# Group norm, attention and projection on one core: evenly filled steps, and the fp16 hi copies made by GpSimd

## The chip, the cores and the metric

The program runs on one core of a Trainium2 chip. The metric is the device time of one execution in microseconds (us); lower is better. Engines are called by their profile names: PE (TensorE; PEld is its weight loads), DVE (VectorE), ACT (ScalarE), POOL (GpSimd), SP (SyncE, which here issues every DMA).

## The reference

For 16 images of 512 channels x 1024 places, in fp32:

```
xn  = groupnorm(x, 32 groups) * norm_g + norm_b
qkv = qkv_w @ xn + qkv_b                    # 1536 x 512
w   = softmax((q*s)^T (k*s))                # 8 heads of 64 channels, 1024 x 1024 each, s = 64**-0.25
out = x + proj_w @ (w v, heads joined) + proj_b
```

## The kernel before

**Precision.** Each fp32 operand of a product is held as a sum of two fp16 tiles, hi (the rounded value) and lo (what is left). A product is three fp16 products: hi*hi, lo*hi, hi*lo. So every value that TensorE reads later is copied twice: once rounded to hi, once as value minus hi.

**Steps.** A batch (one image) is 64 steps. 16 steps belong to one pair of heads (1 to 4), two steps to one block of 128 queries. A first batch and a last batch are written out; the 14 between are one loop, with a jump on every engine at the end of step 63. In step t

- PE makes the scores of tile t+2 (6 matmuls, `score_tile`), transposes the probabilities of tile t into the PSUM tile `turned` (16 matmuls, `turn_tile`), may do one dense chunk, and adds blocks of the attention product of the half before (`attend`, 6 matmuls a block; 8 blocks make a half).
- DVE takes the row maximum of tile t+2 (`max_tile`) and then, when ACT has copied `turned` to fp16 hi (`turned_hi`), the two lo parts (`turned_lo`). PE may transpose tile t+1 only when both lo parts of tile t are done (semaphore `pT_lo`).
- ACT makes the two hi parts, the exponential of tile t+2 (`exp_tile`), and drains the dense chunk from its one PSUM bank.

Behind these, DVE has work that belongs to certain steps only: scaling and biasing half an attention result (t a multiple of 8), its hi copy one step later, the statistics of the next image, its normalisation, and the hi copies of queries, keys and values.

**Dense chunks.** 32 per batch, each 12 matmuls of 512 columns (or 48 of 128 for values): 6 for each of four pairs (q, k, v, two halves each, "q30" being the queries of pair 3, first half; pair 4 is the first pair of the next image), and 8 chunks "p" of the projection of the image before. Two tiny products "g" make the group means and variances. `dense_schedule` says in which step each stands. In a step pair without a dense chunk, each step attends one block; otherwise the odd step attends two. In the schedule before, pairs 1 to 3 take every even step of their first 12, four projection chunks stand in odd steps (17, 21, 23, 29) beside a filled even one, and the even steps 44, 50, 54 and 60 are empty.

**Split of a chunk.** ACT drains the bank into one of two fp32 buffers `qkv32`. In the step after the chunk, DVE writes hi (`qkv_split_hi`, L653), then POOL writes lo (`qkv_split_lo`, L763). When lo is done (`qkv_lo`), ACT may reuse the buffer and SP swaps the halves of q and k between partitions by DMA (`swap_q`, `swap_k`, two DMAs each); `score_tile` of the first tile of a pair waits for both swaps.

**SP's queue** is in program order with waits: every eighth step it stores the reciprocal row sums, waits for that store, and loads them back spread over partitions (`spread_rows`, L897 and L901).

Of the kernel before, what the change touches and what calls it, by code (L numbers as in the profile page):

```python
# [26 lines left out]
F16 = mybir.dt.float16  # L27
# [4 lines left out]
P = 128  # L32
# [7 lines left out]
STATS_STEPS = [1, 3, 5, 7, 9, 11, 13, 15]  # L40
NORMALISE_STEPS = [40, 41, 42, 43, 46, 47, 48, 49]
X_STEPS = [0, 0, 0, 0, 2, 4, 6, 8, 10, 12, 14, 16, 42, 43, 44, 45]
X_BUFS = 4

# [14 lines left out]
def dense_schedule():  # L59

    steps = {1: [0, 2, 4, 6, 8, 10], 2: [16, 18, 20, 22, 24, 26], 3: [32, 34, 36, 38, 40, 42], 4: [46, 48, 52, 56, 58, 62]}
    out = [(t, kind, pair, part) for pair in steps for t, (kind, part) in zip(steps[pair], QKV)]
    out += [(t, "p", 0, part) for part, t in enumerate([12, 14, 17, 21, 23, 28, 29, 30])]  # L70
    out += [(t, "g", 0, part) for part, t in enumerate([25, 31])]
    return sorted(out)


def attention_block(nc, x, norm_g, norm_b, qkv_wT, qkv_b, proj_wT, proj_b, out):
# [32 lines left out]
    with ExitStack() as ctx:  # L108
# [28 lines left out]
        att_first = sb("att_first", [P, 2, S], F16)  # L137
        resid = sb("resid", [P, 2, HALF])
        out_sb = sb("out_sb", [P, 2, HALF])
        ident = sb("ident", [P, P])  # L140
        group_mean = sb("group_mean", [P, P])
# [98 lines left out]
        def proj_place(b, part):  # L240

            if is_batch(b, B):

                return part % CT, part // CT * HALF
            return part // 2, part % 2 * HALF
# [12 lines left out]
        def _(pe):  # L258
# [16 lines left out]
            def dense_chunk(b, chunk, bank):  # L275
# [16 lines left out]
                elif kind == "p":  # L292
                    o, n0 = proj_place(b, part)
                    if part == 0:

                        pe.wait_ge(att_lo, HB * B - 1 if is_batch(b, B) else HB * b)
                        pe.wait_ge(att_moved, 16 * b)
                        pe.wait_ge(w_ready, len(W_PARTS) + 1)
                    if is_batch(b, B) and part == CT:
                        pe.wait_ge(att_lo, HB * B)  # L300
# [137 lines left out]
        def _(act):  # L438
            def drain_dense(b, number, chunk, bank=dense):
# [6 lines left out]
                if kind == "p":  # L446
                    o, _ = proj_place(b, part)
# [52 lines left out]
            def batch(b, first, final):  # L500
                for t in range(TB):
# [9 lines left out]
                    if not final and t - 1 in NORMALISE_STEPS:  # L511
                        n = NORMALISE_STEPS.index(t - 1)
# [39 lines left out]
        def _(dve):  # L552
# [28 lines left out]
            def gn_affine(b, number):  # L581

                n0 = 20 * b + 20
                dve.wait_ge(dense_done, number + 1)
                nc.vector.tensor_scalar(g_var[:, :], dense[:, 0:CT], EPS, None, ALU.add)\
                    .then_inc(gn_done, 1)
                dve.wait_ge(rstd_ready, b + 2)
# [37 lines left out]
            def att_split_hi(b, half, att_read=0):  # L625

                pair, n0 = half // 2, half % 2 * HALF
                dve.wait_ge(att_biased, HB * b + half + 1)
                if half == 0 and begun(count := 16 * b):
# [3 lines left out]
                dst = att_first[:, 0, n0:n0 + HALF] if pair == 0 else att[:, 0, pair, n0:n0 + HALF]  # L633
                nc.vector.tensor_copy(dst, att32[:, :]).then_inc(att_hi, 1)

            def qkv_split_hi(b, chunk):
                _, kind, pair, part = chunk
                n = QKV.index((kind, part))
                dve.wait_ge(qkv_full, 24 * b + 6 * pair + n + 1)
                if kind == "v":  # L640

                    if begun(count := HB * b + 2 * pair - 2):
                        dve.wait_ge(att_done, count)
                    full = qkv32[:, n % 2, :].rearrange("p (s c) -> p s c", c=P)
                    hi = v_sb[:, pair % 2, 4 * part:4 * part + 4, 0, :]
                else:

                    nat = q_nat if kind == "q" else k_nat
                    if begun(count := TB * b + NT * (pair - 1)):

                        dve.wait_ge(scores_ready, count)
                    full, hi = qkv32[:, n % 2, :], nat[:, pair % 2, 0, part * HALF:(part + 1) * HALF]
                nc.vector.tensor_copy(hi, full).then_inc(qkv_hi, 1)  # L653
# [17 lines left out]
            def batch(b, first, final):  # L671
                for t in range(TB):
# [15 lines left out]
                    if t % 8 in (0, 1) and not (first and t < 16):  # L688
# [3 lines left out]
                        elif t == 33 and not first:  # L692
                            att_split_hi(b, 2, dense_base(b) + place_of(first, final, "p", 0, 7) + 1)
# [5 lines left out]
                    if not final and t in NORMALISE_STEPS:  # L699
                        normalise(b, NORMALISE_STEPS.index(t))  # L700
# [7 lines left out]
                    for i, chunk in dense_of(first, final):  # L708
                        if chunk[0] == t and chunk[1] == "g":
                            (gn_mean, gn_affine)[chunk[3]](b, dense_base(b) + i)  # L710
# [18 lines left out]
            gn_affine(-1, 1)  # L729
# [4 lines left out]
            for i, chunk in enumerate(BEFORE[2:]):  # L734
                qkv_split_hi(-1, chunk)
                if i < 3:
# [238 lines left out]
```

## Time and profile before

| | |
|---|---|
| median of 3 runs | 3725.39 us (3723.11 to 3725.49) |
| the profiled execution's own time | 3720.82 us |
| its span in the profile | 3719.1 us |
| PE busy | 3526.2 us, 95% |
| DVE, ACT, POOL busy | 2979.6 (80%), 2684.8 (72%), 928.6 (25%) |
| granted TensorE clock | 0.998 of full speed |

A "busy" TensorE counts matmuls whose ends are modelled and which overlap, so its small pauses are read in the timeline: there the start of each step is the start of its first scores matmul, and `[0.59 <-DVE pT L603]` behind an instruction says that its engine stood idle for 0.59 us before it and what ended that.

### The profile page before, as it was taken

Reading aid. Unit: us, or ns where it says so; the run is one execution under the profiler, and the core shown is the slowest. Engines: PE = TensorE matmul, PEld = TensorE weight load, DVE = VectorE, ACT = ScalarE, POOL = GpSimd, SP = SyncE. Lnnn points to the kernel's source line nnn. Section 1 sums busy time; section 2 is a strip of 40 time slices with the busy share of each in tenths; the row PEclk is TensorE's granted clock in tenths of the full one; section 3 lists DMA queues with packets and bytes.
Section 4 is the critical chain, followed back from the end, with each engine's and each line's share of the span. In section 5 each row is a group of like instructions: output and inputs, shape, how many; then the busy total and the mean of one; then the engine's idle time right before and its main releaser. Section 6 shows DMA issues by size and latency. Waiting matters only on the chain.

```text
span 3719.1 us, 104030 instructions
## 1 busy us (share of the span) xinstructions
PE 3526.2 (95%) x39616; PEld 1953.3 (53%) x39616; DVE 2979.6 (80%) x4423; ACT 2684.8 (72%) x4873; POOL 928.6 (25%) x794
## 2 busy tenths in 40 slices
PE   6999999999999999999999999999999999999998
PEld 3555555455555555555555555555555555555553
DVE  7887887878878788787878878788787887878875
ACT  5776776767777677776767767677677776767765
POOL 3122322222222222222222222222222312223121
PEclk9999999999999999999999999999999999999999
DMA  3112122131221212212121121212212122121121
GB/s 111 41 47 80 56 72 62 50 84 47 73 67 53 84 41 76 69 51 80 50 76 58 56 75 53 78 53 56 76 52 81 50 70 67 49 80 53 41 64 58
DMA packets 181658, 236.43 MB, mean 64 GB/s; under 512 B 18304, under 2 KB 104320, under 8 KB 181120
## 3 DMA queue, kind: packets, MB, share of 16 engines
q1 hardware_dynamic: 181120, 229.20, 21.0%
q8 instruction: 345, 5.65, 0.6%
q14 instruction: 193, 1.58, 0.1%
HBM read 136.33 MB, written 34.08 MB: 46 GB/s over the span
## 4 chain that ended last, share of the span: by engine, by line
PE 73%; DVE 14%; issue 8%; ACT 3%; POOL 1%; DVEq 0%; DMA 0%; POOLq 0%; SPq 0%; ACTq 0%
PE dense L262 32%; PE scores L326 14%; PE att_acc L336 13%; PE turned L348 13%; DVE pT L603 7%; DVE neg_max L596 2%; ACT pT L492 2%; DVE x_in L661 1%; PE dense L355 1%; POOL out_sb L781 0%; DVE dev L575 0%; ACT probs L481 0%; DVE dev L577 0%; POOL rstd L787 0%; PE scores L262 0%
## 5 line engine op out<-in xcount | busy, mean ns | idle before, releaser
L596 DVE TENSOR_REDUCE neg_max<-scores 128x1 f32<-128x1024 f32 x1024 | 1248.0, 1219 | 560.0 <-PE scores L326 550.1
L492 ACT ACTIVATE pT<-turned 128x512 f16<-128x512 f32 x2048 | 1111.4, 594 | 636.0 <-PE turned L348 630.9
L603 DVE TENSOR_TENSOR pT<-turned,pT 128x512 f16<-128x512 f32 x2048 | 1308.9, 681 | 54.6 <-ACT pT L492 53.7
L481 ACT ACTIVATE probs<-scores,neg_max 128x1024 f32<-128x1024 f32 x1024 | 1144.3, 1117 | 133.3 <-DVE neg_max L596 128.3
L348 PEld LDWEIGHTS turned<-ident,probs 64*128 64x128 f32 x16384 | 652.5, 139 | 429.3 <-issue 331.3
L326 PE MATMUL scores<-k_nat,q_nat 64*128 64x512 f16 x3072 | 838.1, 380 | 34.4 <-issue 30.0
L326 PE MATMUL scores<-k_swap,q_swap 64*128 64x512 f16 x3072 | 838.1, 380 | 0.0
L348 PE MATMUL turned<-ident,probs 64*128 64x64 f32 x16384 | 697.6, 224 | 131.6 <-DVE pT L603 129.5
L336 PE MATMUL att_acc<-pT,v_sb 128*64 128x512 f16 x6144 | 775.2, 384 | 0.0
L262 PE MATMUL dense<-xn,w_qkv 128*128 128x512 f16 x3048 | 705.7, 381 | 0.0
L262 PEld LDWEIGHTS dense<-xn,w_qkv 128*128 128x128 f16 x3048 | 278.7, 98 | 320.3 <-issue 5.5
L336 PEld LDWEIGHTS att_acc<-pT,v_sb 128*64 128x64 f16 x6144 | 298.3, 109 | 255.1 <-issue 26.1
L763 POOL TENSOR_TENSOR q_nat<-qkv,q_nat 128x512 f16<-128x512 f32 x128 | 153.1, 1196 | 914.4 <-DVE q_nat L653 914.4
L262 PE MATMUL dense<-w_qkv,xn 128*128 128x128 f16 x6096 | 362.4, 219 | 0.0
L326 PEld LDWEIGHTS scores<-k_nat,q_nat 64*128 64x128 f16 x3072 | 209.9, 94 | 267.9 <-issue 190.0
L262 PEld LDWEIGHTS dense<-w_qkv,xn 128*128 128x128 f16 x6096 | 340.7, 98 | 8.5
L262 PE MATMUL dense<-att,w_proj 128*128 128x512 f16 x1488 | 342.7, 380 | 0.0
L763 POOL TENSOR_TENSOR v_sb<-qkv,v_sb 128x512 f16<-128x512 f32 x128 | 155.2, 1213 | 730.5 <-DVE v_sb L653 730.5
L326 PEld LDWEIGHTS scores<-k_swap,q_swap 64*128 64x128 f16 x3072 | 209.9, 94 | 236.2 <-ACT probs L481 102.1
L763 POOL TENSOR_TENSOR k_nat<-qkv,k_nat 128x512 f16<-128x512 f32 x128 | 151.8, 1186 | 709.4 <-DVE k_nat L653 709.4
L781 POOL TENSOR_TENSOR out_sb<-out_sb,resid 128x512 f32<-128x512 f32 x128 | 162.2, 1268 | 279.9 <-ACT out_sb L450 279.2
L262 PEld LDWEIGHTS dense<-att,w_proj 128*128 128x128 f16 x1488 | 135.8, 98 | 155.4
(65 smaller groups left out, 1726.5 us busy)
## 6 DMA issues: line engine op xcount, KB each, us to landing
x_in<-x SPq DMA_DIRECT2D x240, 256.0 KB, 3.0
q_swap<-q_nat SPq DMA_DIRECT2D x128, 256.0 KB, 3.5
recip_rows<-recip_dram SPq DMA_DIRECT2D x256, 128.0 KB, 2.9
resid<-x SPq DMA_DIRECT2D x128, 256.0 KB, 3.1
out<-out_sb SPq DMA_DIRECT2D x128, 256.0 KB, 2.2
k_swap<-k_nat SPq DMA_DIRECT2D x128, 128.0 KB, 2.4
att<-att_first SPq DMA_DIRECT2D x16, 512.0 KB, 3.1
pT<-qkv_wT SPq DMA_DIRECT2D x3, 768.0 KB, 7.8
```

Of the source, the lines that this page charges most:

```text
L262: last = nc.tensor.matmul(dst, w(i), r(k), start=n == 0 and j == 0, stop=n == count - 1 and j == 2)
L326: last = nc.tensor.matmul(scores[:, t % 2, bank * HALF:(bank + 1) * HALF], q[rows, buf, i, q0:q0 + P], keys, start=j == 0, stop=j == 2)
L336: last = nc.tensor.matmul(att_acc[head * HD:(head + 1) * HD, :], v_sb[:, buf, s, i, head * HD:(head + 1) * HD], pT[:, half % 2, k, s, head ...
L348: last = nc.tensor.transpose(turned[:, bank, s * HD:(s + 1) * HD], probs[rows, t % 2, s * P:(s + 1) * P], ident[rows, rows])
L355: nc.tensor.transpose(dense[0:8, 0:P], recip[:, :], ident[:, :]).then_inc(rows_turned, 1)
L481: nc.scalar.activation(probs[:, t % 2, :], scores[:, t % 2, :], ACT.Exp, bias=neg_max[:, t % 4:t % 4 + 1], accum_out=row_sum[:, t // 8 % 2 ...
L492: nc.scalar.activation(pT[:, t // 8 % 2, 0, :, t % 2, q0:q0 + HD], turned[:, bank, :].rearrange("p (s q) -> p s q", q=HD), ACT.Copy).then_ ...
L596: nc.vector.tensor_reduce(neg_max[:, t % 4:t % 4 + 1], scores[:, t % 2, :], AX.X, ALU.max, negate=True).then_inc(max_ready, 1)
L603: split = nc.vector.tensor_tensor(part[1], turned[:, bank, :].rearrange("p (s q) -> p s q", q=HD), part[0], ALU.subtract)
L661: nc.vector.tensor_scalar(x_of(b, n), x_of(b, n), xn_scale[:, c:c + 1], xn_shift[:, c:c + 1], ALU.mult, ALU.add).then_inc(x_normal, 1)
L763: nc.gpsimd.tensor_tensor(lo, full, hi, ALU.subtract).then_inc(qkv_lo, 1)
L781: nc.gpsimd.tensor_tensor(out_sb[:, part % 2, :], out_sb[:, part % 2, :], resid[:, part % 2, :], ALU.add)\
```

## The change

1. `dense_schedule`: every even step has exactly one chunk. Projection chunks 0 to 3 stand in steps 6, 10, 12, 14, chunks 4 to 7 in 44, 46, 48, 50; g in 21 and 25.
2. The hi copies of q, k and v move from DVE to POOL, as an addition of a tile of zeros; POOL writes hi and lo of a chunk one after the other, in program order two steps behind the chunk (one for the second key half).
3. DVE's other work moves to even steps: statistics, normalisation, and the hi copy of an attention half (two steps after its scaling, not one). The group norm's last small operations are parted: the variance at 25, scale and shift at 26.
4. The projection's chunks 0 to 3 take the first 512 places, 4 to 7 the rest. So of the attention result two other halves (1 and 3) must wait in a spare tile, and SP moves them at step 53, in two DMAs, not one at 33.
5. Steps for ACT's hi copies of the normalised image (`XN_HI_STEPS`) and the loads of x are listed anew.

```diff
-STATS_STEPS = [1, 3, 5, 7, 9, 11, 13, 15]
-NORMALISE_STEPS = [40, 41, 42, 43, 46, 47, 48, 49]
+STATS_STEPS = [2, 4, 6, 8, 10, 12, 14, 16]
+NORMALISE_STEPS = [34, 36, 38, 40, 46, 48, 50, 50]
+XN_HI_STEPS = [42, 44, 45, 46, 48, 50, 51, 52]
...
+    return sorted([(2 * n, *chunk) for n, chunk in enumerate(order)] + [(21, "g", 0, 0), (25, "g", 0, 1)])
+
+def split_step(chunk):
+    at, kind, _, part = chunk
+    return at + 1 if (kind, part) == ("k", 1) else at + 2
...
+        def att_place(half, i):
+            pair, n0 = half // 2, half % 2 * HALF
+            return att_spare[:, i, pair, :] if half in (1, 3) else att[:, i, pair, n0:n0 + HALF]
...
-                    if t % 8 in (0, 1) and not (first and t < 16):
+                    if t % 8 in (0, 2) and not (first and t < 16):
...
-                    for i, chunk in dense_of(first, final):
-                        if chunk[0] + 1 == t and chunk[1] in "qkv":
-                            qkv_split_hi(b, chunk)
...
+                    if not final and t == AFFINE_STEP:
+                        gn_affine(b)
...
         @block.gpsimd
         def _(pool):
+            def qkv_split_hi(b, chunk):
...
+                    full, zero, hi = qkv32[:, n % 2, :], zeros[:, :], nat[:, pair % 2, 0, part * HALF:(part + 1) * HALF]
+                nc.gpsimd.tensor_tensor(hi, full, zero, ALU.add).then_inc(qkv_hi, 1)
...
-                        if at + 2 == t and kind in "qk" and part == 1:
+                        if kind in "qk" and part == 1 and split_step(chunk) + 1 == t:
                             (swap_q if kind == "q" else swap_k)(b, pair)
...
-                    if t == 33:
-                        move_first(b, first, final)
+                    if t == 53:
+                        move_spare(b, first, final)
```

What this does to the order, at three places (line numbers of the changed kernel differ from those of the profile by 5 to 15).

PE in the loop, steps 44 and 45, before: two transposes (`turned`) with one attended block each (`att_acc x6`).

```order
991 L348 MATMUL turned<-ident,probs 128x64 x16
992 L336 MATMUL att_acc<-pT,v_sb 64x512 x6
...
1000 L348 MATMUL turned<-ident,probs 128x64 x16
1001 L336 MATMUL att_acc<-pT,v_sb 64x512 x6
1002 L360 REGISTER_ALU
```

The same two steps in the changed kernel:

```order
983 L355 MATMUL turned<-ident,probs 128x64 x16
984 L307 REGISTER_ALU
985 L269 MATMUL dense<-att,w_proj 128x512 x12
...
993 L355 MATMUL turned<-ident,probs 128x64 x16
994 L343 MATMUL att_acc<-pT,v_sb 64x512 x12
```

Projection chunk 4 came in from step 23, and both blocks are attended in the odd step.

DVE in step 25 before: behind the lo parts stand the hi copy of an attention half, the hi copy of a value chunk, and the first group of small group norm operations.

```order
458 L603 TENSOR_TENSOR pT<-turned,pT 128x8x64
459 L634 CAST att_first<-att 128x512
460 L639 REGISTER_ALU
461 L653 CAST v_sb<-qkv 128x4x128
462 L572 ISA
463 L573 COPY g_mean<-dense 128x4
464 L574 REGISTER_ALU
465 L575 TENSOR_TENSOR dev<-mean_var,g_mean 128x4
466 L576 REGISTER_ALU
467 L577 TENSOR_TENSOR dev<-dev 128x4
```

DVE in step 26 of the changed kernel, and POOL's rows that belong to steps 25 and 26 there:

```order
422 L611 TENSOR_TENSOR pT<-turned,pT 128x8x64
423 L637 REGISTER_ALU
424 L641 CAST att_spare<-att 128x512
425 L595 REGISTER_ALU
426 L596 TENSOR_TENSOR xn_scale<-rstd,g_sb 128x4
427 L597 REGISTER_ALU
428 L598 TENSOR_TENSOR mean_scaled<-g_mean,xn_scale 128x4
429 L599 REGISTER_ALU
430 L600 TENSOR_TENSOR xn_shift<-b_sb,mean_scaled 128x4
431 L603 REGISTER_ALU
432 L604 TENSOR_REDUCE neg_max<-scores 128x1
```

```order
131 L791 ISA
132 L792 TENSOR_TENSOR rstd<-g_var,minus_half 128x4
133 L742 REGISTER_ALU
134 L756 TENSOR_TENSOR q_nat<-qkv,zeros 128x512
135 L769 TENSOR_TENSOR q_nat<-qkv,q_nat 128x512
136 L778 REGISTER_ALU
137 L779 TENSOR_TENSOR att_spare<-att,att_spare 128x512
```

The value chunk's hi copy left DVE; on POOL each chunk now has two rows (`<-qkv,zeros` is hi), and the inversion of the standard deviation (`rstd`) stands ahead of those of q21 (second query half of pair 2).

SP around steps 20 to 24 before: the key swap of pair 2 has a store and a load of the projection ahead of it.

```order
104 L857 DMA q_swap<-q_nat 64x2048 x2
105 L879 REGISTER_ALU
106 L880 DMA out<-out_sb 128x512
107 L874 ISA
108 L874 DMA resid<-x 128x512
109 L860 REGISTER_ALU
110 L864 DMA k_swap<-k_nat 64x2x512 x2
```

SP around steps 27 and 28 in the changed kernel:

```order
105 L865 REGISTER_ALU
106 L868 DMA q_swap<-q_nat 64x2048 x2
107 L907 REGISTER_ALU
108 L908 DMA recip_dram<-recip_turned 8x128
109 L909 REGISTER_ALU
110 L912 DMA recip_rows<-recip_dram 64x4x128 x2
111 L871 REGISTER_ALU
112 L875 DMA k_swap<-k_nat 64x2x512 x2
```

The key swap of pair 2 now stands behind the store and the two loads of the reciprocals, and it has moved from step 24 to 28, two steps ahead of its first reader instead of six; the same holds for pair 4 at step 60.

## Rows read from the trace of the kernel before

**Rows 1.** The page, part 1: busy time and share of each engine.
```profile
PE 3526.2 (95%) x39616; PEld 1953.3 (53%) x39616; DVE 2979.6 (80%) x4423; ACT 2684.8 (72%) x4873; POOL 928.6 (25%) x794
```

**Rows 2.** Busy time by stretch: span, each engine (instructions), granted clock, DMA.
```profile
1179.20:1233.50 54.30, 54.30 (x619) 30.52 (x620) 46.91 (x72) 40.26 (x73) 11.72 (x10) 1.00 0.26 75
1233.50:1299.96 66.46, 65.28 (x674) 35.65 (x672) 46.90 (x70) 43.66 (x79) 16.70 (x14) 1.00 0.25 73
1299.96:1354.20 54.24, 52.25 (x608) 29.13 (x608) 46.28 (x72) 41.88 (x78) 15.21 (x13) 1.00 0.20 60
1354.20:1407.91 53.71, 47.83 (x584) 26.69 (x583) 45.10 (x67) 41.45 (x77) 13.99 (x12) 1.00 0.16 47
...
46.06:262.57 216.51, 196.37 (x2333) 110.08 (x2333) 184.21 (x269) 163.57 (x297) 44.34 (x38) 0.99 0.18 51
262.57:3470.72 3208.15, 3078.53 (x34666) 1708.65 (x34665) 2592.64 (x3866) 2341.43 (x4257) 809.10 (x686) 1.00 0.22 64
3470.72:3719.10 248.38, 229.99 (x2463) 122.26 (x2461) 173.09 (x250) 162.74 (x297) 53.51 (x45) 1.00 0.19 56
```

**Rows 3.** Timeline, steps 1 to 3 of batch 5: start, us, engine, line, operation, [idle before].
```profile
1183.15 0.39 PE L326 MATMUL scores<-k_swap,q_swap 64*128 64x512 f16 x1
1184.02 1.22 DVE L596 TENSOR_REDUCE neg_max<-scores 128x1 f32<-128x1024 f32 x1 [0.20 <-PE scores L326]
1185.16 1.28 DVE L603 TENSOR_TENSOR pT<-turned,pT 128x512 f16<-128x512 f32 x2
1185.82 0.39 PE L326 MATMUL scores<-k_nat,q_nat 64*128 64x512 f16 x1
1186.58 0.71 PE L348 MATMUL turned<-ident,probs 64*128 64x64 f32 x16
1189.92 0.39 PE L326 MATMUL scores<-k_swap,q_swap 64*128 64x512 f16 x1
```

**Rows 4.** Timeline, steps 61 to 63 of batch 5 and the jump.
```profile
1399.80 0.71 PE L348 MATMUL turned<-ident,probs 64*128 64x64 f32 x16 [0.55 <-DVE pT L603]
...
1403.23 0.39 PE L326 MATMUL scores<-k_swap,q_swap 64*128 64x512 f16 x1
...
1407.91 0.38 PE L326 MATMUL scores<-k_nat,q_nat 64*128 64x512 f16 x1 [1.95 <-issue]
```

**Rows 5.** Timeline, steps 26 and 27 of batch 5.
```profile
1276.47 1.16 POOL L763 TENSOR_TENSOR v_sb<-qkv,v_sb 128x512 f16<-128x512 f32 x1 [7.26 <-DVE v_sb L653]
1276.50 1.15 DVE L575 TENSOR_TENSOR dev<-mean_var,g_mean 128x4 f32<-128x4 f32 x1
...
1277.68 1.08 DVE L577 TENSOR_TENSOR dev<-dev 128x4 f32<-128x4 f32 x1
...
1281.46 0.71 PE L348 MATMUL turned<-ident,probs 64*128 64x64 f32 x16 [1.19 <-DVE pT L603]
```

**Rows 6.** Timeline ahead of the first batch.
```profile
34.49 2.66 POOL L763 TENSOR_TENSOR q_nat<-qkv,q_nat 128x512 f16<-128x512 f32 x1 [2.03 <-DVE q_nat L653]
36.05 1.38 DVE L653 CAST k_nat<-qkv 128x512 f16<-128x512 f32 x1
```

**Rows 7.** Groups by line: busy us, mean ns of one, idle before.
```profile
L653 DVE CAST q_nat<-qkv 128x512 f16<-128x512 f32 x128 | 53.6, 419 | 2.0 <-ACT qkv L464 2.0
L567 DVE BATCH_NORM_AGGREGATE mean_var<-stats 128x2 f32<-128x12 f32 x64 | 12.8, 200 | 0.1
L464 ACT ACTIVATE qkv<-dense,qkvb_sb 128x512 f32<-128x512 f32 x128 | 88.1, 689 | 56.8 <-PE dense L262 56.2
```

**Rows 8.** One line, L603: duration in ns, minimum, median, maximum.
```profile
L603 DVE TENSOR_TENSOR pT<-turned,pT x2048: 635/682/693, 48.1 to 3686.6; 128x512 f16<-128x512 f32 x187
```

**Rows 9.** Timeline, step 4 of batch 5; then line L864, DMA from issue to landing.
```profile
1192.80 0.39 PE L326 MATMUL scores<-k_nat,q_nat 64*128 64x512 f16 x1
1194.86 1.25 SPq L901 DMA_DIRECT2D recip_rows<-recip_dram  x2
...
DMA to landing us min/median/max: 2.3/2.4/3.8
```

More of the change, by code:

```diff
@@ L59, in dense_schedule @@
 def dense_schedule():
[L68 to L72, printed above, removed]
+    order = [("q", 1, 0), ("k", 1, 0), ("q", 1, 1), ("p", 0, 0), ("k", 1, 1), ("p", 0, 1), ("p", 0, 2), ("p", 0, 3),
[3 rows of a table added]
+    return sorted([(2 * n, *chunk) for n, chunk in enumerate(order)] + [(21, "g", 0, 0), (25, "g", 0, 1)])
+def split_step(chunk):
+    at, kind, _, part = chunk
+    return at + 1 if (kind, part) == ("k", 1) else at + 2
 def attention_block(nc, x, norm_g, norm_b, qkv_wT, qkv_b, proj_wT, proj_b, out):
@@ L510, in batch @@
                             drain_dense(b, dense_base(b) + i, chunk)
-                    if not final and t - 1 in NORMALISE_STEPS:
-                        n = NORMALISE_STEPS.index(t - 1)
+                    if not final and t in XN_HI_STEPS:
+                        n = XN_HI_STEPS.index(t)
                         if n % CT == 0:
@@ L625, in att_split_hi @@
             def att_split_hi(b, half, att_read=0):
-                pair, n0 = half // 2, half % 2 * HALF
                 dve.wait_ge(att_biased, HB * b + half + 1)
-                if half == 0 and begun(count := 16 * b):
+                if half == 1 and begun(count := 32 * b):
                     dve.wait_ge(att_moved, count)
@@ L632, in att_split_hi @@
                     dve.wait_ge(dense_done, att_read)
[L633 to L653, printed above, removed]
+                nc.vector.tensor_copy(att_place(half, 0), att32[:, :]).then_inc(att_hi, 1)
             def normalise(b, n):
@@ L733, in _ @@
                     weights_lo(n // 2 - 1)
-            for i, chunk in enumerate(BEFORE[2:]):
-                qkv_split_hi(-1, chunk)
-                if i < 3:
-                    weights_lo(i + 3)
+            for i in range(3):
+                weights_lo(i + 3)
             max_tile(0, 0)
@@ L751, in _ @@
         def _(pool):
+            def qkv_split_hi(b, chunk):
+                _, kind, pair, part = chunk
+                n = QKV.index((kind, part))
+                pool.wait_ge(qkv_full, 24 * b + 6 * pair + n + 1)
+                if kind == "v":
+                    if begun(count := HB * b + 2 * pair - 2):
+                        pool.wait_ge(att_done, count)
+                    full, zero = (tile.rearrange("p (s c) -> p s c", c=P) for tile in (qkv32[:, n % 2, :], zeros[:, :]))
+                    hi = v_sb[:, pair % 2, 4 * part:4 * part + 4, 0, :]
+                else:
+                    nat = q_nat if kind == "q" else k_nat
+                    if begun(count := TB * b + NT * (pair - 1)):
+                        pool.wait_ge(scores_ready, count)
+                    full, zero, hi = qkv32[:, n % 2, :], zeros[:, :], nat[:, pair % 2, 0, part * HALF:(part + 1) * HALF]
+                nc.gpsimd.tensor_tensor(hi, full, zero, ALU.add).then_inc(qkv_hi, 1)
             def qkv_split_lo(b, chunk):
@@ L771, in att_split_lo @@
             def att_split_lo(b, half):
-                pair, n0 = half // 2, half % 2 * HALF
                 pool.wait_ge(att_hi, HB * b + half + 1)
-                hi, lo = ((att_first[:, i, n0:n0 + HALF] if pair == 0 else att[:, i, pair, n0:n0 + HALF]) for i in range(2))
-                nc.gpsimd.tensor_tensor(lo, att32[:, :], hi, ALU.subtract).then_inc(att_lo, 1)
+                nc.gpsimd.tensor_tensor(att_place(half, 1), att32[:, :], att_place(half, 0), ALU.subtract)\
+                    .then_inc(att_lo, 1)
             def add_residual(b, part):
@@ L790, in batch @@
                 for t in range(TB):
+                    if t == 0 and not first:
+                        qkv_split_hi(b - 1, DENSE[-1])
+                        qkv_split_lo(b - 1, DENSE[-1])
                     for i, chunk in dense_of(first, final):
-                        if chunk[0] + 1 == t and chunk[1] in "qkv":
+                        if chunk[1] in "qkv" and split_step(chunk) == t:
+                            qkv_split_hi(b, chunk)
                             qkv_split_lo(b, chunk)
@@ L798, in batch @@
                                 invert_std(b)
-                    if t % 8 == 1 and not (first and t < 16):
+                    if t % 8 == 2 and not (first and t < 16):
                         if t >= 16:
@@ L824, in _ @@
             for chunk in BEFORE[2:]:
+                qkv_split_hi(-1, chunk)
                 qkv_split_lo(-1, chunk)
```

63 lines of the change are left out of this document (34 added, 29 removed), and 3 rows, old and new, of the table order.

## The prediction

> **What bounds the kernel.** I read the engines' shares first: PE is busy 95% of the span, DVE 80%, ACT 72%, POOL 25% [rows 1]. That would leave little to win, so the second view is busy time by stretch, for the four quarters (16 steps each) of one loop batch [rows 2]. It shows that the quarters are unlike. The first quarter has 8 dense chunks, one in each even step, and takes 54.30 us with PE busy in all of it. The second has 12 chunks and takes 66.46, the third 7 chunks and 54.24, the fourth only 5 and still 53.71. PE stands idle 1.2, 2.0 and 5.9 us in the last three. A quarter with 5 chunks costs nearly what one with 8 costs: without a dense chunk a step pair does not become shorter by what the chunk takes.
>
> The timeline tells why. In steps 61 and 62 PE idles 0.55 us before the transposes, ended by DVE's lo parts [rows 4]. Without dense work the chain transposes, hi parts, lo parts, next transposes is what ends last, not PE. Full pairs are close to the same chain: in an odd step starting at 1183.15 the maximum starts 0.87 later, the lo parts end at 1186.44 and the next transposes start at 1186.58 [rows 3], 0.14 us after. So a full pair (4.10 us for its even step [rows 3], 2.67 for its odd one) is bound by PE and by DVE's odd step almost at once, and whatever delays DVE in an odd step is paid in full at the next transposes. In even steps DVE has room: with lo parts ending some 3.3 us into the step and the next maximum ready at 4.10 + 0.87 = 4.97, about 1.6 us.
>
> Last, at the jump of the loop PE idles "issue" [rows 4]: step 63 takes 1407.91 - 1403.23 = 4.68, against 2.67 for an odd step, so 2.0 us a batch.
>
> **The change, part by part.** *Even filling.* Every quarter now looks like the first: 8 chunks, one an even step. Four of them cost 4 x 54.30 = 217.2 us [rows 2]. To this come the two group products, which the first quarter lacks; I take 0.5 for both, about one pause like that of [rows 4] (0 if they hide; hardly more, since only attention waits behind them), and the jump, 2.0. The sum, 219.7, stands against 228.71 for this batch (the four quarters added). This part takes out 9.0 us a batch: the 9.1 us of idle PE less the 2.0 at the jump that stay, and 2 us that the crowded second quarter cost above its share.
>
> *hi copies to POOL.* DVE loses 24 copies of 0.42 us a batch [rows 7]. These stood at the end of odd steps, where they only delayed an even step's maximum, which has room, so I credit nothing for them. POOL gains 24 operations. An addition of two fp32 tiles with fp16 output is not in the trace; the nearest is the lo part, 1.16 [rows 5], and the highest POOL time seen is 2.66, while DVE works beside it [rows 6]. I take 1.16, the near one. A chunk then takes POOL 2.3 us in place of DVE's 0.4 and POOL's 1.2, from 0.8 us after the chunk's end (the drain by ACT takes 0.69 [rows 7]); lo is ready some 3.1 us after it. The next user of the buffer is two chunks (two pairs, 13.5 us) behind, attention on values much later, so no drain waits. It would cost if POOL took over 6.7 us a pair; even at 2.66 each it does not.
>
> *Group norm.* In step 26 before, two tiny DVE operations took 1.15 and 1.08 us while POOL worked, and PE idled 1.19 us for it [rows 5]; that is part of the 9.0. In step 21 now, POOL is through with its chunk (0.8 + 2.3 = 3.1 us into the odd step) when DVE gets to them at 3.3. But a new meeting is made at step 26. `rstd` waits for the variance at the end of step 25, so POOL's two rows for q21 come behind it. The variance is there about 0.5 us into step 26, `rstd` taken like another POOL operation ends near 1.6, so hi and lo end at 3.9. DVE's hi copy of the attention half wants to start at 3.3. The trace shows such a copy at 1.38 in place of 0.42 when POOL is at work [rows 6], so it waits 0.6; then POOL's lo part of that half starts between the three scale and shift operations and holds them 1.1 us more, as `dev` was held [rows 5]. DVE is done at about 5.8, not 4.97, 0.8 late; step 27 (with the row transposition, like the step from 1189.92 to 1192.80, 2.88 against 2.67 [rows 3, 9]) has 0.2 to spare. I take 0.5 us a batch, between 0 and 1.2.
>
> *DVE's other work in even steps.* It fits in 1.6 us everywhere. The exception is the aggregates: with statistics on even steps they fall on odd ones (5, 9, 13, 17), between maximum and lo parts, 0.20 each [rows 7]. Starts overlap the end of the operation before (1185.16 against 1184.02 + 1.22 [rows 3]) by 0.1, so 4 x 0.1 = 0.4; between 0 and 0.8. For tight spots that no row prices (scale, bias, reciprocal and statistics in one step at 8 and 16; six steps where ACT copies the normalised image ahead of the hi parts) I take 0.6, between 0 and two pauses like those of [rows 4], 1.1.
>
> *SP.* The key swaps of pairs 2 and 4 now wait behind the reciprocals at steps 28 and 60. The two loads there end their issue at 1196.11, 3.3 us into their step [rows 9]. Two swap issues follow, at 0.6 each like those loads; the second starts at about 4.1 and lands 2.4 later, at 6.5 [rows 9]. The reader's step starts 4.1 + 2.67 = 6.8 after. With the longest landing seen, 3.8 [rows 9], it is 1.1 late. I take 0.3 a batch for both, between 0 and 2.2. The spare tile's move at 53 and the other moved loads have many steps of room.
>
> Sum for this batch: 219.7 + 0.4 + 0.5 + 0.6 + 0.3 = 221.5, against 228.71: 7.2 us less. The 14 middle batches (3208.15, 229.2 each, with some longer jumps that stay [rows 2]) lose 14 x 7.2 = 101. The first batch (216.51 [rows 2]) has no projection chunks; it has as many empty pairs as before, so it loses only the 2 us or so of group norm stalls. In the last, the second quarter sheds its four odd chunks, 66.46 - 1.2 - 54.8 = 10.5, and four later pairs are filled, at (54.30 - 51.7) / 3 = 0.9 each if priced by the fourth quarter without its jump [rows 2], some 3.5; I take 5 of the 7 that remain, as its empty pairs carry no normalisation that a chunk could hide. Together 108. The profiled execution took 3720.82, so 3613; the runs' median lies 4.6 above it, so 3617.
>
> **A rule that speaks against it.** DVE operations on SBUF last as long as the POOL operation beside them [rows 5, 6], while the lo parts, which read PSUM, stay within 635 to 693 ns over all 2048 [rows 8]. The Trainium skill, page "SBUF — State Buffer", section "Who interferes with whom", says that GpSimd shares a port pair with VectorE, that casts and operations with two SBUF inputs need it too, and that whoever starts first keeps the other out for a whole instruction. By that rule each meeting costs a full POOL operation, so step 26 would cost 1.2 and the sum would be 222.2; by the times above, in which the copy comes late into POOL's second row and step 27 has room, it is 221.5.
>
> **Rivals.**
> - *Nothing sticks* (0.19): swaps land in time, step 26 and the tight spots hide. 219.7 a batch, 9.0 less; 14 x 9.0 + 7 = 133, so 3592 by the median. For it: the first quarter's full pairs show no idle PE. Against: the chain is 0.14 us from binding.
> - *The swaps come late, or step 26 costs all of its 0.8 and more* (0.14): 2.2 for the swaps and 1.2 for step 26 in place of 0.3 and 0.5 is 2.6 more a batch, 3617 + 36 = 3653. For it: 0.3 us of room. Against: the median landing fits.
> - *POOL and DVE shut each other out everywhere* (0.04). POOL's work grows by 24 x 1.16 a batch, and DVE's attention copies and biases sit in 16 even steps. If POOL's hi and lo ran there, each such step would wait up to 1.15 + 1.08 as in [rows 5]; with a mean of 1.6, less 0.5 of room that is left there, 16 x 1.1 = 17.6 a batch, against 7.2 won: 3725 + 14 x 10.4 = 3871. It decides from 0.45 us lost at each of the 16. Against it: by the times above, POOL's pair runs from 0.8 to 3.1 us after an even step's end, until 0.4 us into the next, and DVE's copies start at 3.3 there; they miss each other by nearly 3 us except at step 26. The Trainium skill's "Perfetto Trace Analysis", "Optimizing Scalar/DVE Operations", speaks for this rival: moving work between VectorE and GpSimd may not help since they share the port.
> - *No change* (0.03): the step pair is held by something that the first quarter does not show, such as PE waiting for POOL's later lo parts, and takes the 9.0 back: 3725.
>
> The forecast has 0.60.
>
> **How the numbers follow.** This kernel's measurement can tell about 0.2%, 7 us. Faster: 0.60 + 0.19 + 0.14 = 0.93; same 0.03; slower 0.04. The range takes in the first two rivals with both ends of the unknown costs: 3582 (nothing sticks, and DVE's lighter load gives 10 us) to 3664 (the second rival's 3653, and 0.8 more a batch, 11 us, for tight spots at 1.1 and aggregates at 0.7).
>
> **What would show it.** In the profile after, four quarters of a loop batch should be alike, 54 to 55.5 us, the last with 2 us for the jump; PE's pauses before transposes, released by DVE's lo parts, should be left only at step 28 of each batch, about 0.5. POOL's hi should take about 1.2 and POOL be busy near 1375 us (928.6 + 384 x 1.16); DVE's copies stay at 0.42 except at step 26. Wrong would be: PE's first scores of steps 30 and 62 waiting for the key swap by 1 us or more, DVE copies or biases stretched to 1 us in many steps, or quarters that differ by more than 2 us.

## The result: 60 us faster, where 108 were forecast

The changed kernel takes 3664.83 us (3663.4 to 3670.43) against 3724.7 (3723.11 to 3725.49) for the kernel before on the same chip: a ratio of 0.9843 [0.9826, 0.986]. It is 1.6% faster, and faster was forecast, but the time lies 48 us above the 3617 and 0.8 above the end of the range. The profiled execution took 3663.92 with a span of 3662.0.

The page of the kernel after, part 1 (answers to [rows 1]):

```profile
PE 3525.5 (96%) x39616; PEld 1971.1 (54%) x39616; DVE 2879.5 (79%) x4039; ACT 2666.2 (73%) x4873; POOL 1411.1 (39%) x1179
```

Busy time by stretch of the kernel after, columns as in [rows 2]: first the four quarters of one middle batch, then the whole, cut into the start, the first batch, the 14 of the loop, and the last batch with its tail.

```profile
1616.11:1672.01 55.90, 55.84 (x547) 27.93 (x548) 45.64 (x66) 39.75 (x73) 17.06 (x14) 0.97 0.29 87
1672.01:1729.03 57.02, 55.11 (x697) 34.38 (x696) 45.63 (x68) 40.38 (x75) 21.97 (x19) 1.00 0.14 39
1729.03:1783.49 54.46, 54.46 (x621) 30.42 (x620) 44.06 (x63) 42.47 (x79) 24.24 (x21) 1.00 0.19 55
1783.49:1841.75 58.26, 54.48 (x620) 30.52 (x619) 43.67 (x61) 43.33 (x80) 24.42 (x21) 1.00 0.26 79
...
0.00:49.50 49.50, 21.98 (x160) 12.42 (x160) 26.70 (x36) 17.02 (x24) 32.22 (x32) 0.94 0.47 150
49.50:272.20 222.70, 200.71 (x2331) 112.77 (x2332) 177.94 (x247) 162.84 (x297) 75.16 (x63) 0.96 0.17 49
272.20:3415.30 3143.10, 3071.16 (x34666) 1722.35 (x34664) 2506.61 (x3529) 2323.99 (x4257) 1227.51 (x1023) 1.00 0.22 65
3415.30:3662.00 246.70, 231.66 (x2463) 123.61 (x2461) 168.20 (x231) 162.33 (x297) 76.21 (x63) 0.98 0.19 57
```

The reader sees first that the even filling did what it says: the third quarter takes 54.46 with PE busy in all of it, like the first quarter of [rows 2]. Each of the others has a loss of its own. The first, 55.90, is the only one with a granted clock below 1.00. In the second and the fourth PE stands idle 1.9 and 3.8 us, of which the jump explains two.

Against [rows 2], the 14 middle batches give back 65 us where 101 were forecast (224.5 each where 221.95 were); the first batch takes 6.2 more (2 less were forecast), the last 1.7 less (5), and the start 3.5 more (nothing). These four differences, 36 + 8 + 3 + 3.5, are the 51 us by which the trace misses the sum.

The mean of each step over the middle batches names the places. Full pairs take 4.11 and 2.67, as in [rows 3], wherever nothing below is said. The exceptions are odd steps with the row transposition (2.87), even steps behind a longer odd step (3.94 to 4.04), and steps 16, 40 and 42 (4.20, as steps 8, 10, 40 and 42 in the kernel before). The losses, each a mean over the 14 middle batches:

| place | forecast loss, us a batch | in the trace |
|---|---|---|
| step 63, the jump | 2.0 | 2.07 (2.23 at each of the 13 jumps) |
| odd steps with a group product (21, 25) | 0.5 | 0.6 (2.98 each), 0.3 after what steps 22 and 26 give back (3.94, not 4.11) |
| step 28, behind the meeting at 26 | 0.5 | 1.8 (5.81) |
| steps 29 and 61, behind the key swaps | 0.3 | 1.4 (3.14 and 3.58), 1.1 after what steps 30 and 62 give back |
| aggregates | 0.4 | 0.3 |
| tight spots | 0.6 | 0.3 (step 52 alone) |
| step 0, behind the jump | none | 1.0 (4.98 against 3.95) |

**Step 28.** Timeline of DVE and POOL in step 26 and 27 of batch 7 (its step 26 starts at 1706.63, step 28 at 1713.45), then PE's transposes of step 28; columns as in [rows 3].

```profile
1707.09 1.02 POOL L792 TENSOR_TENSOR rstd<-g_var,minus_half 128x4 f32<-128x4 f32 x1 [6.76 <-DVE g_var L590]
1708.08 1.27 POOL L756 TENSOR_TENSOR q_nat<-qkv,zeros 128x512 f16<-128x512 f32 x1
1709.42 1.16 POOL L769 TENSOR_TENSOR q_nat<-qkv,q_nat 128x512 f16<-128x512 f32 x1
1709.83 1.03 DVE L641 CAST att_spare<-att 128x512 f16<-128x512 f32 x1
1710.94 1.16 POOL L779 TENSOR_TENSOR att_spare<-att,att_spare 128x512 f16<-128x512 f32 x1 [0.36 <-DVE att_spare L641]
1710.97 1.15 DVE L598 TENSOR_TENSOR mean_scaled<-g_mean,xn_scale 128x4 f32<-128x4 f32 x1
1712.06 1.27 POOL L756 TENSOR_TENSOR k_nat<-qkv,zeros 128x512 f16<-128x512 f32 x1
1712.15 1.19 DVE L600 TENSOR_TENSOR xn_shift<-b_sb,mean_scaled 128x4 f32<-128x4 f32 x1
1713.27 1.21 DVE L604 TENSOR_REDUCE neg_max<-scores 128x1 f32<-128x1024 f32 x1
...
1715.83 0.71 PE L355 MATMUL turned<-ident,probs 64*128 64x64 f32 x16 [1.56 <-DVE pT L611]
```

Three DVE operations are held by the POOL operation beside them: the copy ends 0.28 us behind q21's lo part, `mean_scaled` ends with the spare half's lo part, `xn_shift` with the hi copy of k21. (`xn_scale`, not shown, fits in between and takes 0.15.) The maximum starts 6.64 us into step 26, where the prediction said 5.8.

**The hi copies.** Groups by line of the kernel after (busy, mean ns, idle before): a hi copy, a lo part, the residual addition, and DVE's copy of the spare halves, of which one a batch is the stretched one above.

```profile
L756 POOL TENSOR_TENSOR q_nat<-qkv,zeros 128x512 f16<-128x512 f32 x128 | 162.5, 1270 | 466.4 <-ACT qkv L471 466.4
L786 POOL TENSOR_TENSOR out_sb<-out_sb,resid 128x512 f32<-128x512 f32 x128 | 162.4, 1269 | 505.7 <-ACT out_sb L457 501.4 <-PE scores L333 4.3
L769 POOL TENSOR_TENSOR q_nat<-qkv,q_nat 128x512 f16<-128x512 f32 x128 | 149.6, 1169 | 10.0
L641 DVE CAST att_spare<-att 128x512 f16<-128x512 f32 x32 | 22.5, 704 | 0.0
```

**The key swap.** SP's queue in step 60 of batch 7 (it starts at 1824.67) and the first scores of step 62.

```profile
1825.49 0.29 SPq L908 DMA_DIRECT2D recip_dram<-recip_turned  x1
1826.73 2.35 SPq L912 DMA_DIRECT2D recip_rows<-recip_dram  x2
1829.19 1.25 SPq L875 DMA_DIRECT2D k_swap<-k_nat  x2
...
1832.58 0.37 PE L333 MATMUL scores<-k_nat,q_nat 64*128 64x512 f16 x1 [1.14 <-DMA k_swap<-k_nat]
```

The two loads start 2.06 us into the step, as in [rows 9], but their issue lasts 2.35 in place of 1.25. In step 28 of the same batch the loads take 1.30, but the swap's own two issues 1.89.

**Step 0.** PE's first scores behind the jump, a dense chunk and the first scores of step 1, in turn from batch 7 to 8; then that step 0 as a stretch.

```profile
1841.75 0.43 PE L333 MATMUL scores<-k_nat,q_nat 64*128 64x512 f16 x1 [2.40 <-issue]
1843.84 3.51 PE L269 MATMUL dense<-xn,w_qkv 128*128 128x512 f16 x12
1847.28 0.39 PE L333 MATMUL scores<-k_swap,q_swap 64*128 64x512 f16 x1
...
1841.75:1847.28 5.53, 5.53 (x35) 2.70 (x36) 3.62 (x6) 2.18 (x4) 0.00 (x0) 0.69 0.03 7
```

PE is busy in all of it, and the step still takes 5.53: the granted clock stands at the lower of its two levels (1.2 and 2.4 GHz) for 3.4 us right behind the pause at the jump. That happens in 9 of the 13 turns behind a jump here; in the kernel before in 2 of 13.

### The profile page after: what moved, and what is told of

It reads as the page before. It is cut to its first block, busy times and chain, and to the rows that moved or that the text cites. A ratio compares the mean times of both kernels' runs of the same rounds, so it can differ in the third digit from the quotient of the medians.

```text
span 3662.0 us, 103729 instructions
## 1 busy us (share of the span) xinstructions
PE 3525.5 (96%) x39616; PEld 1971.1 (54%) x39616; DVE 2879.5 (79%) x4039; ACT 2666.2 (73%) x4873; POOL 1411.1 (39%) x1179
## 4 chain that ended last, share of the span: by engine, by line
PE 85%; DVE 4%; DMA 3%; issue 3%; SPq 2%; ACT 2%; POOL 0%; DVEq 0%; ACTq 0%; POOLq 0%
PE dense L269 34%; PE scores L333 19%; PE att_acc L343 16%; PE turned L355 14%; DMA k_swap<-k_nat 2%; DVE pT L611 1%; SPq L912 1%; DVE neg_max L604 1%; ACT probs L488 1%; DMA recip_dram<-recip_turned 1%; SPq L875 1%; ACT pT L499 1%; PE dense L362 1%; DVE mean_scaled L598 0%; DVE att_spare L641 0%
## 5 line engine op out<-in xcount | busy, mean ns | idle before, releaser
L355 PEld LDWEIGHTS turned<-ident,probs 64*128 64x128 f32 x16384 | 660.3, 139 | 331.2 <-issue 223.2
L343 PE MATMUL att_acc<-pT,v_sb 128*64 128x512 f16 x6144 | 765.7, 384 | 0.0
L269 PE MATMUL dense<-xn,w_qkv 128*128 128x512 f16 x3048 | 714.9, 385 | 3.2 <-ACT recip_turned L505 3.2
L786 POOL TENSOR_TENSOR out_sb<-out_sb,resid 128x512 f32<-128x512 f32 x128 | 162.4, 1269 | 505.7 <-ACT out_sb L457 501.4
L756 POOL TENSOR_TENSOR v_sb<-qkv,zeros 128x512 f16<-128x512 f32 x128 | 162.4, 1269 | 485.0 <-ACT qkv L471 483.8
L756 POOL TENSOR_TENSOR q_nat<-qkv,zeros 128x512 f16<-128x512 f32 x128 | 162.5, 1270 | 466.4 <-ACT qkv L471 466.4
L756 POOL TENSOR_TENSOR k_nat<-qkv,zeros 128x512 f16<-128x512 f32 x128 | 164.0, 1281 | 275.6 <-ACT qkv L471 273.2
```

Source lines behind the costliest of these rows:

```text
L269: last = nc.tensor.matmul(dst, w(i), r(k), start=n == 0 and j == 0, stop=n == count - 1 and j == 2)
L343: last = nc.tensor.matmul(att_acc[head * HD:(head + 1) * HD, :], v_sb[:, buf, s, i, head * HD:(head + 1) * HD], pT[:, half % 2, k, s, head ...
L355: last = nc.tensor.transpose(turned[:, bank, s * HD:(s + 1) * HD], probs[rows, t % 2, s * P:(s + 1) * P], ident[rows, rows])
L756: nc.gpsimd.tensor_tensor(hi, full, zero, ALU.add).then_inc(qkv_hi, 1)
L786: nc.gpsimd.tensor_tensor(out_sb[:, part % 2, :], out_sb[:, part % 2, :], resid[:, part % 2, :], ALU.add)\
```

## Experiments

Theory A: the losses are separate and each has its place and cause. Step 28 is the meeting of group norm, copy and POOL at 26; steps 29 and 61 are the swaps' place behind the reciprocals on SP's queue; step 0 is the clock that follows the pause of the jump; the hi copies on POOL are worth nothing. Theory B holds for each the nearest other cause, which its expectation names. The times are compared with the changed kernel's 3664.8; each ratio is to the kernel before.

### Scale and shift two steps later

```diff
-AFFINE_STEP = 26
+AFFINE_STEP = 28
```

> One edit to the changed kernel: scale and shift of the group norm go from step 26 to step 28. Theory A (in step 26 each of these small DVE operations waits for a whole POOL operation, 1.15 and 1.19 us): step 28 falls from 5.81 to 4.0 us, and the swap behind it comes earlier, so step 29 falls from 3.14 to 2.7 to 2.9; 15 batches x 2.1 = 31 us less, 3633. Rival B (the variance and rstd ahead of POOL's two rows of q21 make DVE late by the attention copy alone, 1.03 in place of 0.42): step 28 stays above 5.0 and the kernel above 3650.

Measured: 3631.89 us, ratio 0.9747 [0.9731, 0.9763], 33 less. PE's waits for DVE's lo parts (line, releaser, line: us in total, times, longest) in the kernel after and here:

```profile
PE turned L355 <- DVE pT L611: 50.2, 45, 2.3
```

```profile
PE turned L355 <- DVE pT L611: 26.8, 30, 2.3
```

One wait a batch is gone, and step 28 takes 4.03. In the trace the three small operations stand where POOL is idle:

```profile
1706.27 0.15 DVE L596 TENSOR_TENSOR xn_scale<-rstd,g_sb 128x4 f32<-128x4 f32 x1
1706.46 0.16 DVE L598 TENSOR_TENSOR mean_scaled<-g_mean,xn_scale 128x4 f32<-128x4 f32 x1
1706.65 0.16 DVE L600 TENSOR_TENSOR xn_shift<-b_sb,mean_scaled 128x4 f32<-128x4 f32 x1
...
1707.96 1.27 POOL L756 TENSOR_TENSOR v_sb<-qkv,zeros 128x512 f16<-128x512 f32 x1 [3.76 <-ACT qkv L471]
```

So the meeting is the cause. Step 29 stayed at 3.18, where A had 2.7 to 2.9, so the swap of pair 2 isn't late because step 28 is. Of the 33 us, 14 x 1.78 = 25 are step 28's; some 9 came from step 0, which ran at the lower clock in 3 turns, not 9.

### The swaps ahead of the reciprocals on SP's queue

```diff
-                    if t % 8 == 4 and not (first and t < 8):
-                        spread_rows(b, t // 8 - 1)
                     for i, chunk in dense_of(first, final):
                         at, kind, pair, part = chunk
                         if kind in "qk" and part == 1 and split_step(chunk) + 1 == t:
                             (swap_q if kind == "q" else swap_k)(b, pair)
+                    if t % 8 == 4 and not (first and t < 8):
+                        spread_rows(b, t // 8 - 1)
```

> One edit to the changed kernel: in a step that has both, SP issues the key swap ahead of the store and loads of the reciprocals (steps 28 and 60). Theory A (the swap lands late because it stands behind those DMAs): step 29 falls from 3.14 and step 61 from 3.58 to 2.67; 15 x 1.4 = 20 us less, 3644. Rival B (the swap is late because POOL's two rows make the lo part late, or because the DMA lands slowly): steps 29 and 61 stay over 3.0, and the time within 7 us of 3664.

Measured: 3644.76 us, ratio 0.9777 [0.976, 0.9794], 20 less. PE's waits for the key swap, in the kernel after and here:

```profile
PE scores L333 <- DMA k_swap<-k_nat: 24.0, 29, 4.5
```

```profile
PE scores L333 <- DMA k_swap<-k_nat: 4.5, 1, 4.5
```

Steps 29 and 61 take 2.67, and the one wait that is left is ahead of the first batch. The place in the queue is the cause. Steps 30 and 62 become 0.16 longer each, so a batch gains 1.1 and not 1.4 from it; the rest is step 0 again, at the lower clock in 6 turns.

### The loop written out

```diff
-            with engine.Fori(1, B - 1) as b:
+            for b in range(1, B - 1):
                 batch(b, False, False)
```

> One edit to the changed kernel: the 14 middle batches are written out in place of a loop. Theory A (the jump stops PE for 2.0 us, and in 10 of its 13 turns the granted clock falls to 1.2 GHz right behind it for 3.4 us, which costs step 0 1.6 us): step 63 falls to 2.67 and step 0 to 3.95 to 4.1 in every batch; 13 x 2.1 + 10 x 1.55 = 43 us less, 3621. Rival B (the clock falls for another reason, not the pause of the jump): only the 27 us of the pause are won, and as many steps at the lower clock are left, 3637. Rival C (code of that length is loaded as slowly in line as after a jump): within 7 us of 3664 or slower.

Measured: 3628.95 us, ratio 0.9739 [0.9723, 0.9756], 36 less. Step 63 is 2.66 in every batch, and step 0 4.11. In the 14 middle batches the clock falls once (in batch 12, behind PE's wait for the swap at step 30), where it fell 9 times. So the pause at the jump costs 2.07 a batch itself, and where the clock falls behind it about 1.6 more (5.54 against 3.95). A's mechanism holds. Its 43 us were 7 too many: it counted 10 falls, where the trace has 9; step 0 becomes 4.11, as behind any short odd step, not 3.95; step 29 waits 0.28 longer for its swap, and the aggregates cost 0.07 more each.

### The hi copies back on DVE

```diff
                     for i, chunk in dense_of(first, final):
+                        if chunk[0] + 1 == t and chunk[1] in "qkv":
+                            qkv_split_hi(b, chunk)
```

These lines stand in DVE's step, behind the lo parts; POOL writes lo only, as in the kernel before.

> One part of the change undone: the hi copies of q, k and v are made by DVE again, in the step after the chunk, behind the lo parts; the even filling and all else stay. Theory A (the filling makes the gain; hi on POOL gives nothing, since on DVE the copies only use room in even steps): not slower than 3664; step 26 loses one of its meetings, as POOL has only one row for q21 and k21, so step 28 falls from 5.81 to 4.5 to 5.2, and the start is 3 us shorter: 3640 to 3660. Rival B (DVE has no room left once every even step is full, so 24 copies of 0.42 delay the transposes): 0.2 to 0.4 us for each, 70 to 130 us slower, 3735 to 3795.

Measured: 3631.97 us, ratio 0.9742 [0.9726, 0.9759], 33 less. The groups of the copies (busy, mean ns, idle before):

```profile
L641 DVE CAST att_spare<-att 128x512 f16<-128x512 f32 x32 | 13.4, 418 | 0.0
L660 DVE CAST q_nat<-qkv 128x512 f16<-128x512 f32 x128 | 55.2, 431 | 1.5 <-ACT qkv L471 1.5
```

Step 28 takes 4.20. At step 26 POOL has one row for q21, not two, so DVE's copy keeps its 0.42 and only `mean_scaled` is held (1.15). The start is 3 us shorter. DVE with 24 more copies a batch loses only 0.25 at step 23. The time lies 8 us below A's range. Some 9 of the 33 us are step 0's, which ran at the lower clock in 3 turns, not 9; the other 24 lie within what A allowed. In this schedule, then, the hi copies on POOL cost time, through step 28 and the start.

### TensorE kept busy in the first batch

```diff
+                    if first and t in (6, 10, 12, 14):
...
+                        for c in range(CT):
+                            split_product(dense[:, :], lambda i: w_qkv[:, i, c, 0:P], lambda i: xn[:, i, c, 0:HALF], c, CT)
```

Twelve matmuls whose result nobody reads stand in the four steps of the first batch that have no projection chunk.

> The changed kernel with one addition: in the first batch, which has no projection chunks, PE makes 12 products that nobody reads in each of the steps 6, 10, 12 and 14. Theory A (the first batch lost 8 us because PE idles in those steps and its clock is then granted at 1.2 GHz: 10.2 us of it from 73.9 and 3.4 us from 94.3): the falls behind step 6 go, step 8 falls from 8.36 to 5.6 us, and although PE does more, the first batch falls from 222.7 to 214 to 218; 3657 to 3661 in all. Rival B (the clock falls for the slow start before step 6, or in another place): the falls stay and the four steps add 0.7 to 1.2 us each, 3667 to 3669.

Measured: 3662.28 us, ratio 0.9835 [0.9819, 0.9852]: no gain beyond the spread. In the kernel after the clock falls to 1.2 GHz at 43.1, 73.9 and 94.3; here the last two falls are gone and step 8 takes 5.62, not 8.36. But the first batch takes 230.0, not 222.7: the added work costs what the clock gives in its first quarter (59.0 against 57.8), the clock falls at 234.0 and 271.6 instead, and steps 29, 52 and 61 are longer. That the whole is no slower comes from elsewhere: the lower clock follows 4 jumps, not 9, and the tail has no fall before its very end. A had the place of the falls, not the gain.

### All three together, with the hi copies on either engine

The first three edits in one kernel; in the second, the hi copies on DVE as well.

> The changed kernel with three edits together: scale and shift at step 28, the key swap issued ahead of the reciprocals, the middle batches written out. Theory A (the three losses are separate): the gains measured alone add up, 33 + 20 + 36 = 89, less what the clock gave back twice (about 5): 3575 to 3585. Rival B (they share a cause, as a late step 28 made the swap late): 3595 or more.

> The same three edits, with the hi copies of q, k and v on DVE. Theory A (once scale and shift meet no POOL operation, it does not matter which engine makes the hi copies, but for 3 us at the start where POOL's longer chain delays the first swap): 3 us less than with hi on POOL, within 4. Rival B (hi on POOL has a price of its own in the steps): 8 us less or more. Rival C (DVE relieved of the copies is worth something once nothing else waits): 5 us slower than with hi on POOL or more.

Measured: 3578.19 us, ratio 0.9606 [0.959, 0.9622], with hi on POOL; 3581.3, ratio 0.9615 [0.9599, 0.9631], with hi on DVE. The three alone gave 33 + 20 + 36 = 89, together 87: they are separate. Once no meeting is left, the engine of the hi copies makes only 3 us of difference, hardly more than the spread of the runs, and in favour of POOL, where A had 3 in favour of DVE and C 5 or more in favour of POOL. In the trace POOL's kernel does start 2 us later, as A said, but DVE's loses 0.22 a batch at step 23 (2.89) and some 2 in its first batch, where the clock falls at step 52.

### Only the hi copies on POOL, in the kernel before

The schedule of before, with `qkv_split_hi` on POOL ahead of the lo part and nothing else changed.

> The kernel before with one part of the change alone: POOL makes the hi copies of q, k and v, in the step after the chunk, ahead of lo; the schedule stays. Theory A (the copies on DVE only used room that even steps have): within 15 us of 3725; the start 3 us longer, and step 27 up to 1 us shorter, since POOL is done earlier when dev and dev2 come. Rival B (POOL's two rows meet DVE's attention copies and normalisation, which stand at the end of odd steps there): 1 us in 16 or more steps, 3950. Rival C (DVE's load was what held the steps): 24 x 0.42 us a batch come back, 3570.

Measured: 3734.95 us, ratio 1.0032 [1.002, 1.0043], 10 us slower than before. Timeline of steps 49 to 51 of batch 5:

```profile
1364.87 1.28 POOL L746 TENSOR_TENSOR k_nat<-qkv,zeros 128x512 f16<-128x512 f32 x1
1365.49 0.94 DVE L635 CAST att<-att 128x512 f16<-128x512 f32 x1
1366.22 1.22 POOL L759 TENSOR_TENSOR k_nat<-qkv,k_nat 128x512 f16<-128x512 f32 x1
1366.36 1.37 DVE L643 TENSOR_SCALAR x_in<-x_in,xn_scale,xn_shift 128x512 f32<-128x512 f32 x1
...
1370.20 0.71 PE L349 MATMUL turned<-ident,probs 64*128 64x64 f32 x16 [2.24 <-DVE pT L604]
```

One meeting goes (step 27 falls from 4.27 to 3.13), another comes: here a copy of 0.42 takes 0.94 and a normalisation 1.37, and step 51 grows from 3.66 to 5.10. Behind this pause of PE the clock falls in 13 of the 14 batches, and step 52 grows from 4.51 to 4.99. About half of the 10 us is step 0, at the lower clock in 5 turns here and 2 in the kernel before; so the move itself costs some 5. The Trainium skill, page "Perfetto Trace Analysis", section "Optimizing Scalar/DVE Operations", says that moving work between GpSimd and VectorE might not help, as they share a read port. The runs agree: nothing won in the old schedule, 3 us in a schedule without meetings. So the gain of the changed kernel is the new schedule's. How much of it the filling gives, and how much DVE's other work moved to even steps, was not tried apart.

### The best version

The three edits, the aggregates one step later (in an even step), and hi on DVE ahead of the first batch alone.

```diff
-                    aggregate = not final and t - 1 in STATS_STEPS[1::2]
+                    aggregate = not final and t - 2 in STATS_STEPS[1::2]
```

> The kernel with the three edits and hi on POOL, with two more: the aggregates of the statistics go one step later, to even steps, and ahead of the loop DVE makes the hi copies (POOL in the loop). Theory A (an aggregate in an odd step stands in the way of the next transposes; POOL's longer chain delays the first swap by 3 us): steps 6, 10, 14 and 18 fall by 0.07 to 0.15 us each, 15 x 0.4 = 6, and the start by 2 to 3: 3569 to 3573. Rival B (the transposes there wait for something else): steps 6, 10, 14 and 18 stay, 3575 to 3577.

Measured: 3565.4 us (3564.9 to 3568.43), ratio 0.9577 [0.9561, 0.9593]: 159 us less than before and 99 less than the changed kernel. Steps 6, 10 and 14 take 4.11, not 4.25, and 18 takes 4.20, not 4.34, so an aggregate in an odd step costs 0.14 where PE has no other wait; the start is 2 us shorter, and in the last batch the clock falls only 2 us before the end. The two additions give 13 us where A had 5 to 9: the aggregates 7.8 (A: 6) and the start 2. Most of the rest comes because the clock is low for a shorter time in step 0 of the first batch and in the tail, which was not forecast. A stretch of 1000 us in its middle, then the same stretch of the kernel whose loop alone is written out:

```profile
2000.00:3000.00 1000.00, 999.61 (x11376) 562.13 (x11375) 809.89 (x1159) 758.07 (x1388) 397.78 (x331) 1.00 0.23 67
```

```profile
2000.00:3000.00 1000.00, 983.48 (x11116) 551.55 (x11115) 804.17 (x1134) 745.83 (x1368) 391.68 (x326) 1.00 0.23 67
```

PE idles 0.4 us in 1000 there, and 16.5 in the other.

## Why the prediction was right or wrong

The step that failed is the list of losses that the sum adds to four full quarters. Step 26 stood in it with 0.5 a batch and measured 1.8; the swaps stood with 0.3 and measured 1.1 after what the next steps give back; the lower clock behind the jump, 1.0 a batch, was not in it; aggregates and tight spots came 0.4 cheaper. That accounts for the 36 us of the middle batches to within 2. Outside the loop, the start (3.5) and the first batch's share of the same losses had no term at all. The filling itself came out as forecast.

- **Even filling: right.** Full pairs cost what [rows 3] show in every quarter, and PE's waits at steps 27, 33 and 45 to 62 that DVE's lo parts ended are gone. The jump's 2.0 and the group products' 0.5 measured 2.07 and 0.6 (0.3 after what the next steps give back). With the losses taken out, a middle batch of the best version takes 218.3, where four first quarters and the group products made 217.7.
- **Hi copies on POOL: no gain, as forecast, but a price that was set too low.** They were credited with nothing and charged only through step 26. The three comparisons of engines give from 33 us lost (9 of them the clock's; most of the rest is step 28 and the start) to 3 gained. They take 1.27 us, not 1.16: the nearest row was not the lo part but POOL's other addition of two fp32 tiles, the residual (L781 in the kernel before, L786 here). POOL is busy 1411 us, where 1375 were forecast.
- **Step 26: the mechanism was right, its size was not.** The copy is delayed by 0.6 (1.03 for 0.42), and an operation is held for a whole one of POOL's, as forecast. Missed was who stands behind in POOL's queue: k21's hi copy follows the spare half's lo part at once and holds the second small operation as well. With one meeting (hi on DVE) the step loses 0.17, as the room swallows most of it; with a delayed copy and two meetings it loses 1.8, for 0.5 forecast. The Trainium skill, page "SBUF — State Buffer", section "Who interferes with whom", says that whichever engine starts first keeps the shared ports for its whole instruction. The trace agrees, with 1.15 and 1.19 us for operations that take 0.16 alone; by that rule the prediction had put step 26 at 1.2, nearer than its own 0.5, and with it one follows POOL's queue row by row until DVE is through.
- **Swaps: the second rival's mechanism, at half its price.** The sum took [rows 9]'s 1.25 for the loads' issue and 2.4 for the landing; in step 60 of batch 7 the loads take 2.35, and the median landing is 2.7. 1.4 a batch was lost (1.1 after what steps 30 and 62 give back), for 0.3 forecast and 2.2 in the rival. The spread could be read from the kernel before, where the issue of one load (L901) takes 0.57 to 1.81 us.
- **The clock: not in the prediction at all.** It costs 1.0 a batch at step 0. The kernel before showed it: its step 0 takes 5.6 in two turns, and it was not looked for. In the first batch the falls at 43.1, 73.9 and 94.3 make step 8 2.6 and step 0 1.8 longer than before; step 8's loss is made up by emptier steps beside it (steps 1 to 15 take 52.1 us, 52.2 before), so of that quarter's time only step 0's stays lost. In the last batch a fall at 3627.1 stretches the tail, and step 29 is 1.1 longer for its swap.
- **The first batch: wrong.** The meeting and the swaps come there too (step 28 1.8, step 61 1.1 longer). Step 52 is long as well (6.15): its transposes wait 1.97 us for DVE's lo parts, since in step 50, which has no dense chunk there, DVE makes an attention copy and two normalisations ahead of its next maximum. That was read from the trace, not tried.
- **The start: wrong.** Nothing was forecast, and 3.5 us were lost: POOL writes hi and lo one after the other there, with nothing to hide them. Hi back on DVE, in the whole kernel or ahead of the loop alone, gives 2 to 3 of it back.

What stays open is why 9 of 13 jumps are followed by the lower clock in this kernel and 2 to 6 in the others with a loop. PE's pause before the fall is alike in turns with and without it (step 63 4.6 to 5.1). What the traces do show is that a pause comes first: in all eleven, each fall in the middle batches stands right behind a pause of PE, at a jump or at a wait (the shortest of these pauses is 1.56 us, at step 28), and the three kernels that have no such pause left have no fall there. Nor are the falls scattered: in the changed kernel they come in eight turns in a row, with the swaps ahead in every second turn from batch 3 to 11. So the gain of a single edit can hold some us of luck with the clock, as in the first two experiments; with the loop written out that part is gone.

## What to carry to other kernels

When work is moved to another engine, follow that engine's queue row by row from the first meeting until the other engine is through: an operation of 0.16 us can cost a whole one of the neighbour, and so can the next. A DMA that is moved behind others on a queue gets the spread of their issue times, not their median; two steps of room were too few. Once the pairs are bound by TensorE, look for what happens between batches: a pause at a loop's jump cost itself and, in many turns, a slower clock behind it, and writing the loop out gave back both.

## What the runs showed that was not expected

- The granted clock fell to 1.2 GHz for 3.4 us behind the pause of about 2 us at 9 of 13 jumps, though PE was busy in all of the step that followed; that step took 5.5 us in place of 3.95.
- Two 128x4 operations in a row took 1.15 and 1.19 us, where they take 0.16 alone.
- Twelve added matmuls in each of four steps removed two falls of the clock in the first quarter of a batch; two others came later in it.
